# Class token's chain between the first score pairs, halved fetch for the second stack, a changed last stack, expert weights split in the last turn and nine zero row stores

### Which function is being tuned?

```python
h = tok(x)                                  # gray, two 3x3 edge filters, abs, sum / 2
h = concat([cls_tok, h], axis=1)            # [16, 257, 256]
h = h + attn(layernorm(h))                  # q, k, v; causal, window 128; softmax; W_out
y = layernorm(h)
# _L0_ffn_ref(y):
q, k, v = split(rmsnorm(y, ln1_w) @ wqkv.T) # 16 query heads, 4 key and value heads, rope on q and k
y = y + softmax(causal(q @ k.T * scale)) @ v @ wo.T
t = rmsnorm(y, ln2_w).reshape(-1, 256)
topw, topi = top_k(softmax(t @ gate_w.T), 2); topw = topw / sum(topw)
out = sum over e of (silu(t @ w1[e].T) * (t @ w3[e].T)) @ w2[e].T * weight[e]
return h + y + out
```

### What does the change do?

The class token's steps after its first attention value become sixteen steps beside the turns of the first stack. The second stack's queries and keys are fetched in two halves. The middle steps of the first image, and of the last one, stand in earlier turns, and the last stack uses the buffers `qst[0]` and `kst[0]`. The expert weights are loaded one expert at a time, four before the last stack's end is waited for, and split between the steps of the last image. Nine stores of zero rows take the place of sixteen indirect ones, three on GpSimd and six on SyncE. Some tiles of slot 1 are placed later in SBUF. The diff, cut to its core:

```diff
+        def late(z):
+
+            s = z.s
             z.h0 = sb(A, f"h0{s}", [P, NT, D])
...
+            if s == 0:
+                late(z)
...
+        late(slots[1])
+        prob = [sb(A, f"prob{n}", [P, 2, TC]) for n in range(4)]
...
-        w13l = sb(M, "w13l", [P, KT, NE, 2 * FFN], F32R)
-
-        w13h = sb(M, "w13h", [P, KT, NE, 2 * FFN], F32R)
+        w13l = sb(M, "w13l", [P, NE, KT, 2 * FFN], F32R)
+
+        w13h = sb(M, "w13h", [P, NE, KT, 2 * FFN], F32R)
...
+        LAST_MIDDLE = {0: ["o1"], 1: ["n1", "tr_o1"], 2: ["out1"], 3: ["sum2"], 4: ["norm2"], 5: ["hn"], 6: ["tr_y2"], 7: ["qkv2"],
+                       8: ["rope"], 10: ["qk2", "low2"], 11: ["queries_end", "keys_end"]}
+        LAST_BACK = {0: ["o2"], 1: ["n2"], 2: ["tr_o2"], 3: ["out2"], 4: ["sum3"], 5: ["xn"], 6: ["tr_x"], 7: ["lgt"], 8: ["choose"],
+                     9: ["rank"], 10: ["drank", "scatter"], 11: ["weights"]}
...
-                       8: ["q1", "lq1", "k1", "lk1"], 9: ["v1"], 15: ["queries0", "keys0"]}
+                       8: ["q1", "lq1", "k1", "lk1"], 9: ["v1"], 10: ["qpart0"], 11: ["kpart0"], 15: ["qpart1", "kpart1"]}
+        FIRST_MIDDLE = {0: ["o1"], 1: ["n1", "tr_o1"], 2: ["out1"], 3: ["sum2"], 4: ["norm2"], 5: ["hn"], 6: ["tr_y2"], 7: ["qkv2"],
+                        8: ["rope"], 10: ["qk2", "low2"], 11: ["queries1", "keys1"]}
+        CLASS = {0: ["cls_o"], 1: ["cls_out"], 2: ["cls_res"], 3: ["cls_norm2"], 4: ["cls_hn"], 5: ["cls_h"], 6: ["cls_rows"],
+                 7: ["cls_kturn"], 8: ["cls_k"], 9: ["cls_o2"], 10: ["cls_out2"], 11: ["cls_res2"], 12: ["cls_xn"], 13: ["cls_x"],
+                 14: ["cls_lgt"], 15: ["cls_pick"]}
...
-                                      "cls_keys", "tr_y1", "q1", "lq1", "k1", "lk1", "queries0", "keys0", "v1", "cls_rest")]
+                                      "cls_keys", "tr_y1", "q1", "lq1", "k1", "lk1", "queries0", "keys0", "v1", "cls_scale")]
                  + lead((1, 0, 0))
-                 + run(None, (1, 0, 0), None, [(1, 1, FIRST_FRONT), (2, 0, LOAD), (2, 1, LOAD)])
+                 + run(None, (1, 0, 0), None, [(1, 0, CLASS), (1, 1, FIRST_FRONT), (2, 0, LOAD), (2, 1, LOAD)])
                  + [(1, 0, "pv30")] + lead((1, 1, 0))
-                 + run(None, (1, 1, 0), None, [(1, 0, MIDDLE), (2, 0, THIRD_FRONT), (2, 1, LATE_IMAGE), (1, 0, FETCH[1]),
-                                               (2, 0, QUERIES[0])])
+                 + run(None, (1, 1, 0), None, [(1, 0, FIRST_MIDDLE), (2, 0, THIRD_FRONT), (2, 1, LATE_IMAGE), (2, 0, QUERIES[0])])
...
-        LAST = ([x for x in BODY if x[0] < 2] + [(1, 0, "pv31"), (1, 1, "keys1")] + lead((1, 1, 1))
-                + run(None, (1, 1, 1), None, [(1, 0, BACK)])
-                + [(1, 1, "pv31")] + [(1, 1, x) for n in sorted(BACK) for x in BACK[n]])
+                + TURN4)
+        LAST = ([x for x in BODY if x[0] < 2][:-len([x for x in TURN4 if x[0] < 2])]
+                + run((1, 1, 0), (1, 0, 1), None, [(1, 1, LAST_MIDDLE)])
+                + [(1, 0, "pv31")] + lead((1, 1, 1))
+                + run(None, (1, 1, 1), None, [(1, 0, LAST_BACK)])
+                + [(1, 1, x) for x in ("pv31", "o2", "split0", "n2", "tr_o2", "split1", "out2", "split2", "sum3", "split3", "xn", "tr_x",
+                                       "split4", "lgt", "split5", "choose", "rank", "drank", "scatter", "split6", "split7")])
...
+        def stack(i, s, a):
+
+            return 0 if (at[0] is last and i * 2 + s == B - 1) else a
...
+                held = stack(i, s, a)
+                if i * 2 + s == B - 1 and a == 1:
+                    sp.wait_ge(sem("st"), (order_of(i, s, 0) + 1) * PAIRS)
...
+            def query_part(i, s, part):
+
+                half = slice(PAIRS * part, PAIRS * (part + 1))
+                done = sem(("qhead00", "qst01")[part])
+                sp.wait_ge(sem("st"), (QUADS, PAIRS)[part])
+                sp.dma_start(qst[0][0:33:32, half].bitcast(F32), qst[0][8:41:32, half].bitcast(F32)).then_inc(done, 16)
+                sp.wait_ge(sem("qd01"), 16)
+                for c, level in enumerate((0, 0, 1, 1)):
+                    sp.dma_start(qst[0][spread(c), half].rearrange("d h q -> d (h q)").bitcast(F32),
+                                 qd[1][0][level].rearrange("(d h) f -> d (h f)", d=HD)[:, 2 * P * PAIRS * part:2 * P * PAIRS * (part + 1)])\
+                        .then_inc(done, 16)
...
-            def gate_up_weights(i, s):
-
-                if at[0] is last and i * 2 + s == B - 2:
-                    sp.wait_ge(sem("st"), (order_of(ITERS - 1, 1, 0) + 1) * PAIRS)
-                    sp.wait_ge(sem("scat0"), 64 * ITERS + 16)
-                    sp.wait_ge(sem("res_saved0"), 16 * ITERS + 1)
-                    for e in range(0, NE, 2):
-                        sp.dma_start(w13l[:, :, e:e + 2].bitcast(F32), w13[:, :, e:e + 2])\
-                            .then_inc(sem(f"w13_{e}"), 16)
+            def weights(i, s):
+
+                sp.wait_ge(sem("bands"), 1)
+                sp.dma_start(lnm[:], ln2).then_inc(sem("lnm"), 16)
+                sp.wait_ge(sem("scat0"), 64 * ITERS + 16)
+                sp.wait_ge(sem("res_saved0"), 16 * ITERS + 1)
+                for e in range(NE):
+                    if e == NE // 2:
+                        sp.wait_ge(sem("st"), 2 * B * PAIRS)
+                    sp.dma_start(w13l[:, e].bitcast(F32), w13[:, :, e]).then_inc(sem(f"w13_{e}"), 16)
...
+            sp.wait_ge(sem("zpos"), 1)
+            for e in range(NE // 2 - 1, NE + 1):
+                row = sp.value_load(zpos[0:1, e:e + 1], min_val=0, max_val=DUMP - P)
+                sp.dma_start(hs[bass.ds(row, P), :], zrow[:]).then_inc(sem("zero"), 16)
...
             sp.wait_ge(sem("tile_i"), 1)
-            sp.wait_ge(sem("zero"), 16 * 2 * NE)
+            sp.wait_ge(sem("zero_first"), 16 * (NE // 2 - 1))
+            sp.wait_ge(sem("zero"), 16 * (NE + 1 - (NE // 2 - 1)))
...
-                for k in range(2):
-                    pool.indirect_dma_start(out=hs, out_offset=bass.IndirectOffsetOnAxis(ap=zpos[:, k, e:e + 1], axis=0),
-                                            in_=zrow[:], in_offset=None).then_inc(sem("zero"), 16)
+            for e in range(NE // 2 - 1):
+                pool.indirect_dma_start(out=hs, out_offset=bass.IndirectOffsetOnAxis(ap=zpos[:, e:e + 1], axis=0),
+                                        in_=zrow[:], in_offset=None).then_inc(sem("zero_first"), 16)
...
+            def weights_high(e):
+                act.wait_ge(sem("lnm"), 16)
+                act.wait_ge(sem(f"w13_{e}"), 16)
+                act.wait_ge(sem("st"), (2 * B - 1) * PAIRS)
+                for k in range(KT):
+                    act.activation(w13h[:, e, k], w13l[:, e, k].bitcast(F32), ACT.Copy, scale=lnm[:, k:k + 1])\
+                        .then_inc(sem("w13_high"), 1)
...
+            def weights_low(e):
+                for k in range(KT):
+                    dve.wait_ge(sem("w13_high"), KT * e + k + 1)
+                    dve.scalar_tensor_tensor(out=w13l[:, e, k], in0=w13l[:, e, k].bitcast(F32), scalar=lnm[:, k:k + 1],
+                                             in1=w13h[:, e, k].bitcast(F32), op0=ALU.mult, op1=ALU.subtract)\
+                        .then_inc(sem("w13_split"), 1)
...
+            def class_product(i, s, g, turned, w, width):
+
+                g_free(pe, i, s, g)
+                pe.wait_ge(*read(i, s, turned))
+                for k in range(KT):
+                    ins = pe.matmul(gbank(i, s, g)[:, 0:width], fk[k], w[:, k], start=(k == 0), stop=(k == KT - 1))
+                ins.then_inc(sem("g_written"), 1)
...
+            link(dve.memset(zrow[:], 0.0))
+            link(dve.tensor_copy(zrow[:, D + 4:D + 5], small[:, 60:61]))
+            link(dve.tensor_tensor(zposf[:, 0:NE], counts[:], small[:, 45:53], ALU.add))
+            link(dve.tensor_scalar(zposf[:, 0:NE], zposf[:, 0:NE], small[:, 41:42], None, ALU.add))
+            link(dve.tensor_scalar(zposf[:, NE:NE + 1], zposf[:, NE - 1:NE], float(P), None, ALU.add))
+            dve.tensor_copy(zpos[:], zposf[:]).then_inc(sem("zpos"), 1)
+            for e in (NE - 2, NE - 1):
+                weights_low(e)
```

More of the change, by code:

```diff
@@ L38 @@
 MT += MT % 2
-GAP = 1472
+GAP = 1488
 EPAIRS = (MT - 4) // 2
@@ L202, in vit_tower @@
             z.pos = sb(A, f"pos{s}", [P, NT, 2], I32)
+        slots = []
+        for s in range(2):
+            z = Slot()
+            slots.append(z)
+            z.s = s
+            z.xin = sb(A, f"xin{s}", [P, NT, C3, HW])
+            z.hf = sb(A, f"hf{s}", [P, NT, D])
+            z.bnf = sb(A, f"bnf{s}", [P, NT, 6])
+            z.stf = sb(A, f"stf{s}", [P, NT, 2])
+            z.vaf = sb(A, f"vaf{s}", [P, NT])
+            z.rstdf = sb(A, f"rstdf{s}", [P, NT])
+            z.qhl = sb(A, f"qhl{s}", [P, 2, 2, 2 * P], F32R)
+            z.khl = [sb(A, f"khl0{s}", [P, 2, 2, KC], F32R), sb(A, f"khl1{s}", [64, 2, 1, KC], F32R)]
+            z.v = [sb(A, f"v1{s}", [P, NT, NH, HD + 1])]
```

(67 more changed lines are left out.)

145 lines of the change are left out of this document (78 added, 67 removed), and 3 rows, old and new, of the table CLS.

### Where does the old version spend its time?

One profiled execution on the slowest core, in us unless ns is written; L12 is line 12 of the kernel. 1 busy time (PEld: TensorE's weight loads), 2 busy tenths in 40 slices (PEclk: granted clock), 3 DMA queues, 4 the chain that ended last, 5 costly groups with the idle time before them and its releaser, 6 DMA issues.

```text
span 1598.8 us, 28886 instructions
## 1 busy us (share of the span) xinstructions
PE 1335.3 (84%) x9511; PEld 1075.0 (67%) x9512; DVE 886.0 (55%) x3146; ACT 552.2 (35%) x997; POOL 395.7 (25%) x550
## 2 busy tenths in 40 slices
PE   1556779899999999998999998857139999999994
PEld 0344567777777777787787777745138888888883
DVE  4343457667767777777777776734543333333331
ACT  1112324444444444443444444422312222222221
POOL 6000111122221121221221122121333333333332
PEclk9777889999999999999999999987559999999997
DMA  3213144343444345245245234221633223232324
GB/s 119 80 48 81 46 108 134 98 116 113 119 116 137 95 116 153 79 126 153 69 130 159 77 109 123 63 62 32 244 149 52 48 48 52 47 53 47 52 48 126
DMA packets 72276, 152.87 MB, mean 96 GB/s; under 512 B 12218, under 2 KB 51051, under 8 KB 67755
## 3 DMA queue, kind: packets, MB, share of 16 engines
q1 hardware_dynamic: 57866, 130.95, 28.5%
q0 software_dynamic: 14304, 20.53, 7.1%
HBM read 96.99 MB, written 56.27 MB: 96 GB/s over the span
## 4 chain that ended last, share of the span: by engine, by line
PE 64%; DMA 10%; DVE 8%; ACT 5%; issue 5%; SPq 4%; POOL 3%; POOLq 0%; DVEq 0%
PE bank L1137 6%; PE unit L1137 6%; PE unit L1024 5%; PE bank L1000 4%; DMA qst<-mT 4%; PE bank L918 4%; PE bank L950 4%; PE bank L940 4%; ACT prob L774 3%; PE unit L1152 3%; PE bank L1152 3%; PE unit L1025 3%; DMA qd<-qhl 3%; PE bank L1037 3%; PE unit L972 2%
## 5 line engine op out<-in xcount | busy, mean ns | idle before, releaser
L774 ACT ACTIVATE prob<-unit 128x768 f32<-128x768 f32 x256 | 207.6, 811 | 206.5 <-PE unit L1027 199.9
L1025 PE MATMUL unit<-qst,kst 128*128 128x256 f32 x512 | 200.8, 421 | 0.0
L1024 PE MATMUL unit<-mask_t,identb 128*128 128x384 bf16 x512 | 172.9, 338 | 26.7 <-DMA qst<-mT 21.5
L1351 DVE TENSOR_REDUCE mx<-unit 128x2 f32<-128x512 f32 (+1 forms) x256 | 175.6, 686 | 5.5 <-PE unit L973 4.6
L973 PE MATMUL unit<-kst,qst 128*128 128x256 f32 (+1 forms) x512 | 162.5, 376 | 0.0
L972 PE MATMUL unit<-mask_s,identb 128*128 128x256 bf16 (+1 forms) x512 | 140.8, 293 | 3.9 <-DVE mx L1351 3.7
L1346 DVE COPY scls<-bank 128x2 f32<-128x2 f32 x256 | 39.8, 156 | 169.3 <-PE bank L966 167.7
L419 POOL TENSOR_TENSOR idle<-small 128x1 f32<-128x1 f32 x159 | 29.9, 188 | 388.4 <-DMA acc<-yo,orow 169.6
L1000 PE MATMUL bank<-prob,v 128*17 128x256 f32 (+1 forms) x2048 | 110.6, 335 | 13.1 <-ACT prob L774 6.5
L701 POOL DMA_INDIRECT acc<-yo,orow x72 | 112.6, 1564 | 11.7 <-issue 2.3
L1027 PE MATMUL unit<-qst,kst 128*128 128x128 f32 x512 | 114.9, 224 | 0.0
(11 more groups left out here) (267 smaller groups left out, 2980.5 us busy)
## 6 DMA issues: line engine op xcount, KB each, us to landing
qst<-qd SPq DMA_DIRECT2D x128, 256.0 KB
kst<-kd SPq DMA_DIRECT2D x64, 258.0 KB, 5.6
qd<-qhl SPq DMA_DIRECT2D x32, 512.0 KB, 2.9
xin<-in_x SPq DMA_DIRECT2D x32, 384.0 KB, 6.6
xt<-hs SPq DMA_DIRECT2D x72, 132.0 KB, 2.1
kd<-khl SPq DMA_DIRECT2D x16, 516.0 KB, 3.9
w13l<-in_w SPq DMA_DIRECT2D x4, 2048.0 KB, 15.5
kst<-kd SPq DMA_DIRECT2D x64, 64.5 KB, 3.0
```

What stands on the lines that cost most here:

```text
L774: act.activation(prob[p % 4][:], unit[1][:, :, 0:TC], ACT.Exp).then_inc(sem("exp"), 1)
L1024: pe.matmul(o[:, 0:TC], identb[:], mask_t[:, a], start=True, stop=False)
L1025: pe.matmul(o[:, 0:2 * P], kst[a][:, key_place(n, a), 2:P + 2], qst[a][:, n], start=False, stop=False)
L1351: dve.tensor_reduce(z.mx[:, 1, heads], far[:, :, skip:KC], AX.X, ALU.max).then_inc(sem("max"), 1)
```

### How fast was the old version?

| | us |
|---|---|
| median of 3 runs | 1597.45 (1595.76 to 1598.98) |
| profiled execution | 1600.62 |
| its span | 1598.8 |
| PE busy | 1335.3 (84%) |
| DVE busy | 886.0 (55%) |
| ACT busy | 552.2 (35%) |
| POOL busy | 395.7 (25%) |

### What was expected?

Up to the experts PE and DVE together bound score stacks, latency the places where PE stands; expert tiles keep their work. Gains 14 + 9 + 7 + 8 + 18 = 56 us, less 5, give 1546 us, between 1532 and 1562.

### Did it help?

The edit saved 3.3% of the run time.

The changed kernel takes 1546.62 us (median of 4 runs, 1541.73 to 1551.17), the kernel before 1598.22 us beside it; the ratio is 0.9665, with a 95% interval from 0.9628 to 0.9702. The profiled execution after has a span of 1544.1 us, 54.7 us less than 1598.8; the medians differ by 51.6 us.

A forecast was written before the change was run, and what follows sets the result against it.

The forecast's parts named there:

- First scores at 70, 22 us earlier: Start: with the class chain moved into the first stack, scores wait only for stored queries and keys, at 70 not 92.
- 8 us charged for class steps within the stack: First stack: the moved class chain's work comes back there, PE being busy 31.7 of 42 us; 8 us charged, gain 14.
- Halves leave 4 us of the second gap: Ahead of the second stack: fetching in halves, the first within the stack ahead, leaves 4 of 13 us; gain 9 us.
- the first two terms: Class token moved into the first stack, gain 14 us; second stack's fetch in halves, gain 9 us.
- The third gap, 7 us from steps in earlier turns: From 199 to 209 us, with 1.7 us of PE work: middle steps moved to earlier turns free 7 us.
- The last stack, 8 us: PE waits 11.1 us for its queries; another buffer lets them in during the stack ahead; 8 us counted.
- The turn to the experts, 18 us: PE's 45.0 us wait for the first token tile: zero stores no longer end last, tile asked for near 1157; gain 18.
- the hold-up of 6 us for splits within the last chain: Turn to the experts: weight splits placed within the last chain hold it up about 6 us.
- From the scatter to the asking for the tile: Turn to the experts: zero stores on GpSimd and SyncE no longer end last; leftover splits and about 8 us index work follow.
- 5 us taken off for fixed order: Whole kernel: 5 us taken off the summed gains because steps in a fixed order wait for one another.
- w2 behind the tile: Turn to the experts: the load of w2 still comes behind the first token tile; no size given.
- The strongest way to slower: Class steps and splits hold PE and DVE for their whole latency: gains eaten plus some 10 us, 1608 us; slower 0.02.

### Why the forecast of 1546 us came out

The forecast was 1546 us from a sum of 56 us less 5, and 1546.62 us was measured. The direction and the total are right. The terms are less so: they missed by up to 7 us each and the misses cancel, so that the total came this close is luck.

The main cause of the gain is at the start. By the eighth pair of scores of the third stack the changed kernel is 37.4 us ahead of the kernel before, of 54.7 us in all, and PE stands there for one fetch (13.08 us), where it stood for the class chain and for two more fetches. Three parts of the change were put back, one at a time. With the class chain ahead of the scores that pair came 9.3 us later (the kernel took 1559.51 us), with the second stack's fetch whole 10.2 us later counted from the first scores (8.7 us on the clock of the trace; 1560.59 us), and with the third stack's fetch behind other images' steps 6.8 us later counted from the second stack's start, beside the same kernel without that step (1557.20 against 1548.09 us). That is about 26 of the 37 us. The rest was not tried alone; most of it is in sight. PE stood 8.15 us before the change until the class token's row had been scattered, which it no longer does: with the chain ahead again, but without that wait, PE began its second pair at 85.91 us, where the kernel before began it at 92.84, so 6.9 us earlier.

- **First scores at 70, 22 us earlier.** They came at 71.35, and PE's wait ended with the keys' DMA. The copy from another place of the same trace (13 us with 1.5 us of work) was a good measure: PE stood 13.08 us.
- **8 us charged for class steps within the stack: mis-sized.** From the second pair to the next stack it took 45.0 us with the steps in it and 44.0 us with them ahead. PE was idle 9.7 us of it with the steps and 9.8 without: the steps cost PE's own work for them, about 1 us, and their 7.4 us on DVE fell into time in which DVE had nothing to do. (From the first scores to PE's stop before the second stack the kernel before took 43.9 us and the changed one 46.5, so 2.5 by that measure.) The charge should have been PE's own work.
- **Halves leave 4 us of the second gap.** They left none: PE stood 11.06 us there before and does not stand now. With the charge above, the first two terms came to 28.6 us and not 23.
- **The third gap, 7 us from steps in earlier turns: the size was near (8.8 us by the eighth pair), the reason wrong.** With the steps back at the old turns, but the fetch still ahead, nothing was lost (68.6 us against 69.2 between the same marks). With the fetch behind the other image's store and halo rows as well, PE stood 12.44 us again. The cause is the order in SyncE's queue: an issue took its place behind stores that waited for the next image's front. The diff shows this in the order of the lists: `FETCH[1]` stood behind the tables of the other images, and the fetch now stands in `FIRST_MIDDLE`, ahead of them.
- **The last stack, 8 us: 2.2 us measured.** From the first scores of the stack ahead to those of the last it took 50.2 us before and 48.0 after, and with the middle steps at the loop's turns again 50.2. PE's wait for the fetch fell from 11.1 to 2.2 us, but the squeezed steps make it wait in the stack ahead, 4.5 us in one place for the rotated rows.
- **The turn to the experts, 18 us: 11.4 us measured, and here the step that failed is the hold-up of 6 us for splits within the last chain.** From the last products with v to the scatter it took 23.6 us before (1111.24 to 1134.82) and 38.3 after (1068.05 to 1106.33), so 14.7 us more. The forecast added up split times and left out when the first weights land. SyncE asks for them at 1069.66, once the image ahead has been scattered, they are there at 1075.46, and the first split stands ahead of the last chain's `osum` in DVE's order. PE's wait at that place grew from 1.9 to 9.1 us, so by 7.2; at the two places behind it, where later splits stand, it grew from 4.2 to 7.8 and from 2.2 to 6.1 us, so by 7.5, near the 6 us of the forecast. In the seven traces with splits in the chain the scatter came 36.5 to 36.8 us after SyncE asked for the weights, but 35.5 to 39.4 us after the last products with v: the chain hung on the weights. With all splits behind the chain the turn was 7.4 to 9.3 us shorter (1541.81 us).
- **From the scatter to the asking for the tile: the size was near, the reason only in part.** It took 41.0 us before and 15.0 after, 26 us less where the terms imply 24 (18 and the 6 of the hold-up). The forecast named the stores alone. With sixteen stores put back the stretch took 29.9 us, so the stores are worth 14.8 us, and 11.2 us were gained without them: DVE no longer waits 9.31 us for the scatter's DMA, and the places of the zero rows are known 1.0 us after the scatter begins and not 12.7. The Trainium skill ("Perfetto Trace Analysis", DMA Optimizations) says that balancing DMAs across the engines that can issue them may help where making descriptors is the bottleneck; the trace agrees: sixteen stores on GpSimd alone took 1.3 us each and were what the tile waited for, while with three there and six on SyncE, in 6.24 us, the stores were through before the index. How much of this is the second queue is open, since there are also nine stores and not sixteen; by the 1.3 us each, nine on GpSimd alone from 1113.14 on would have been issued by about 1125, an estimate, 5 us behind the index.
- **5 us taken off for fixed order.** As a lump it had no place; the real losses to order are the 14.7 us in the last chain and the waits in the stack ahead of the last, and the gains larger than forecast at the start paid for them.
- **w2 behind the tile** held: PE stood 4.6 us for it (4.2 before), 12.3 us after it was asked for. The Trainium skill ("DMA: Bandwidth & Descriptors", Anatomy of one DMA) fits a transfer as 2.0 us and the bytes at 436 GB/s, for GpSimd's path; for the 4.19 MB of w2 that is an estimate of 11.6 us, and the 12.3 us of this SyncE transfer come near it.

The strongest way to slower (every step holding PE and DVE for its whole latency, 1608 us) did not come about. Only the last chain, the one place with no other work to fill the waits, went that way.

### What carries over to other kernels?

Small dependent steps are nearly free inside a stretch where the engine that runs most of them has idle time (1 us of PE's time for the class token's whole second part), and hold everything up, with the DMA ahead of them, in a last chain with nothing beside it (14.7 us). A fetch that an engine will stand for should be first in its issuing queue as soon as its source is stored; behind another image's stores PE stood 12.4 us for it and not 3.0, and no engine's busy time shows it. When a sum comes out right, compare it mark by mark, and take a mark just ahead of the change: here the terms were off by 2 to 7 us and cancelled, and one execution differed from another by up to 5 us before the last stack was reached.

### What did the runs show that was not expected?

- A stack after a standing PE ran at a low clock only for a short time. With the second stack's fetch whole, PE had stood 11.36 us, and the granted clock was 0.56 in the next 4 us and 1.00 in the 8 us behind them (2.4 GHz is 1.0 and 1.2 GHz is 0.5). Before the change PE had stood 11.06 us ahead of the same stack, and the clock was 0.55 in its first 9 us and 0.66 again in its last 10; the whole stack took 48.3 us there and 46.0 with the fetch whole. What set the difference was not tried.
- A lead at a stack's first scores need not last. The third stack's first scores came 42.1 us earlier, its eighth pair 37.4 us: SyncE was then busy with another image's rows and fetch (164.65 to 171.84 us), and the maxima's rows stood behind them, a wait of 4.7 us on PE.
